# A two-layer graph network: layer 0's V accumulated by input tiles in eight PSUM banks, and the search for repeated edges moved behind it

**Profile.** One profiled execution on the slowest core, in us unless ns is written; L12 is line 12 of the kernel. 1 busy time (PEld: TensorE's weight loads), 2 busy tenths in 40 slices (PEclk: granted clock), 3 DMA queues, 4 the chain that ended last, 5 costly groups with the idle time before them and its releaser, 6 DMA issues.

```text
span 495.2 us, 7723 instructions
## 1 busy us (share of the span) xinstructions
PE 449.8 (91%) x2718; PEld 422.5 (85%) x2718; DVE 352.3 (71%) x759; ACT 249.3 (50%) x566; POOL 215.9 (44%) x180
## 2 busy tenths in 40 slices
PE   3999999999999999999999999988799999618892
PEld 3999888999999999899999988868699999617881
DVE  4798778786444458888888884677677777738836
ACT  4654444454333334676676664406466666616421
POOL 7111125476442262687778772000047877830000
PEclk9999999999999999999999999999899999957897
DMA  8899964334343498333333334991000000036003
GB/s 269 305 262 213 411 233 127 106 115 128 125 127 128 127 293 233 49 38 45 43 44 45 43 44 140 287 415 62 0 3 1 2 2 1 1 112 270 1 0 129
DMA packets 26896, 61.64 MB, mean 124 GB/s; under 512 B 13168, under 2 KB 14576, under 8 KB 26352
## 3 DMA queue, kind: packets, MB, share of 16 engines
q1 hardware_dynamic: 14416, 54.78, 32.6%
q0 software_dynamic: 12448, 6.46, 9.8%
HBM read 51.81 MB, written 9.40 MB: 124 GB/s over the span
## 4 chain that ended last, share of the span: by engine, by line
PE 67%; POOL 11%; DVE 10%; DMA 4%; issue 4%; ACT 2%; SPq 1%; DVEq 0%; POOLq 0%; ACTq 0%
PE psum L1088 20%; PE psum L1090 20%; PE psum L1089 19%; POOL tab_score L500 11%; PE psum L1203 3%; PE psum L1124 2%; DMA w_raw<-in_w_stream 2%; DVE p L1019 2%; DMA sc<-tab_score 1%; DMA tab_score<-score_e,idx 1%; DVE sc L1014 1%; DVE w_lo L736 1%; PE psum L1300 1%; DVE at_lo L1027 1%; DVE stats L918 1%
## 5 line engine op out<-in xcount | busy, mean ns | idle before, releaser
L484 POOL DMA_INDIRECT tab_count<-same,idx x51 | 84.5, 1656 | 35.6 <-DMA tab_count<-same,idx 24.0
L466 POOL DMA_INDIRECT tab_mask<-wedge,idx x51 | 54.4, 1067 | 94.5 <-DMA tab_mask<-wedge,idx 73.2
L500 POOL DMA_INDIRECT tab_score<-score_e,idx x51 | 59.0, 1157 | 73.0 <-SPq L402 57.5
L736 DVE TENSOR_TENSOR w_lo<-w_raw,w_hi 128x1024 fp32r<-128x1024 f32 x55 | 67.7, 1232 | 21.3 <-ACT w_hi L512 21.1
L1088 PE MATMUL psum<-xT_hi,w_hi 128*128 128x384 f32 x192 | 66.7, 348 | 8.3 <-DVE w_lo L777 6.5
L1300 PE MATMUL psum<-lr_hi,onehot 128*128 128x260 f32 x306 | 73.4, 283 | 0.0
L1301 PE MATMUL psum<-lr_lo,onehot 128*128 128x260 f32 x306 | 73.3, 282 | 0.0
L1090 PE MATMUL psum<-xT_hi,w_lo 128*128 128x384 f32 x192 | 65.6, 342 | 0.0
L1089 PE MATMUL psum<-xT_lo,w_hi 128*128 128x384 f32 x192 | 65.6, 341 | 0.0
L512 ACT ACTIVATE w_hi<-w_raw 128x1024 fp32r<-128x1024 f32 x55 | 57.8, 1052 | 10.2 <-DMA w_raw<-in_w_stream 8.3
L1300 PEld LDWEIGHTS psum<-lr_hi,onehot 128*128 128x128 f32 x306 | 57.9, 189 | 0.0
(11 more groups left out here) (203 smaller groups left out, 1070.7 us busy)
## 6 DMA issues: line engine op xcount, KB each, us to landing
w_raw<-in_w_stream SPq DMA_DIRECT2D x60, 512.0 KB, 3.7
tab_score<-far SPq DMA_DIRECT2D x2, 2304.0 KB, 15.8
src_row<-in_srcL SPq DMA_DIRECT2D x1, 3264.0 KB, 13.5
dst_row<-in_dstL SPq DMA_DIRECT2D x1, 3264.0 KB, 19.9
sc<-tab_score SPq DMA_DIRECT2D x4, 768.0 KB, 9.2
xT_raw<-in_xT SPq DMA_DIRECT2D x4, 384.0 KB, 4.9
xn<-in_x SPq DMA_DIRECT2D x1, 1536.0 KB, 17.0
xn<-in_bo POOLq DMA_DIRECT2D x3, 512.0 KB, 14.3
```

The lines of the kernel that those rows point to most:

```text
L466: eng.indirect_dma_start(tab_mask[i], bass.IndirectOffsetOnAxis(ap=idx0[:, t:t + 1].bitcast(U32), axis=0), wedge[:, t:t + 1], None).then_i ...
L484: eng.indirect_dma_start(tab_count[t % 2], bass.IndirectOffsetOnAxis(ap=idx1[:, t:t + 1].bitcast(U32), axis=0), same[:, t:t + 1], None, co ...
L500: eng.indirect_dma_start(tab_score[t % 2], bass.IndirectOffsetOnAxis(ap=idx1[:, t:t + 1].bitcast(U32), axis=0), score_e[:, NT + t, :], Non ...
L736: eng.tensor_tensor(w_slot(w_lo, wo_lo, down_lo, g), w_raw[:, g % RAW, :], w_slot(w_hi, wo_hi, down_hi, g).bitcast(F32), ALU.subtract).the ...
```

**Old kernel.**

| what | value |
|---|---|
| median of 3 executions | 499.26 us (495.97, 499.26, 503.16) |
| the profiled execution | 496.99 us, its span 495.2 us |
| TensorE busy, share of the span | 449.8 us, 91% |
| VectorE, ScalarE, GpSimd busy | 352.3, 249.3, 215.9 us |
| chain that ended last | TensorE 67%, GpSimd 11%, VectorE 10%, DMA 4% |
| mask scatters (51) | first starts at 29.8 us, last at 168.6 us |
| count scatters (51) | first starts at 177.9 us, last at 296.1 us |
| score scatters of layer 1 in the chain | 367 to 438 us |

**Reference program.**

```python
# layer 0: x is 384 x 1024, every weight 1024 x 1024, 16 heads of 64
mask = full((N, N), -inf)
mask[src, dst] = softplus(edge_type_weights)[edge_type - 1]   # a repeated edge: the last one holds
mask[i, i] = w[3] where it is still -inf
q = x @ wq.T + bq;  k = x @ wk.T + bk;  v = x @ wv.T + bv
q2 = q @ wiq.T + biq;  k2 = k @ wik.T + bik;  v2 = v @ wiv.T + biv
out = softmax(q2 @ k2.T / 8 + mask) @ v2          # per head
x = layernorm(x + out @ wo.T + bo)
# layer 1: RMS norm, W_down (1024 x 256), Wl and Wr (256 x 256), a score per edge and head,
# softmax over the edges into each node, sum, W_up (256 x 1024)
x = layernorm(x + layer1(x))
```

**Patch.** The weights of V arrive by input tile: a chunk holds the rows of one input tile for all eight output tiles. TensorE adds each chunk's products into all eight banks, 24 matmuls of 128x384 as before, and V is evacuated once all eight chunks are in. x loads in five pieces (1, 1, 2, 2, 2 tiles) with the first chunks between them, and the small inputs behind these. The edge search starts behind the first chunk of V2 (with chunk 8 instead of chunk 1), and its groups are taken in the order 0, 6, 12, 1, 7, 13, ..., so that the three tables (18, 18 and 15 tiles now) fill level, without the lag of six steps. VectorE's preparation of keys (in the turn of chunk 1), the softplus of the edge weights and `edge_values` move into its loop over V's chunks, cut from the diff below.

```diff
 MASK_TABS = 3
-MASK_TILES = ET // MASK_TABS
-MASK_LAG = 6
+MASK_GROUPS = -(-EG // MASK_TABS)
+MASK_TILES = [GT * min(MASK_GROUPS, EG - MASK_GROUPS * i) for i in range(MASK_TABS)]
+GROUP_ORDER = [MASK_GROUPS * i + k for k in range(MASK_GROUPS) for i in range(MASK_TABS) if MASK_GROUPS * i + k < EG]
 NN = N * N
...
 V0, V2_, K0, K2_, Q0, Q2_, O0, DOWN, LR, UP, CHUNKS = 0, 8, 16, 24, 32, 40, 48, 56, 58, 59, 61
-XP = 4
+X_PIECES = [slice(0, 1), slice(1, 2), slice(2, 4), slice(4, 6), slice(6, 8)]
+X_PIECE = [0, 1, 2, 2, 3, 3, 4, 4]
 RAW = 3
...
 BQ, BK, BV, BIQ, BIK, RMSW = range(6)
+
+
+def evac_bank(g):
+
+    return g if g < V2_ else evac_number(g) % 2
...
         evac_lo = sem("evac_lo")
+        v_step = sem("v_step")
         proj_done = sem("proj_done")
...
-            if V2_ <= g < K0:
+            if g == V2_ - 1:
+                eng.wait_ge(proj_done, FT)
+            elif g < V2_:
+                eng.wait_ge(v_step, g + 1)
+            elif V2_ <= g < K0:
                 eng.wait_ge(v2_done, g - V2_ + 1 if g < K0 - 1 else FT + NT - 1)
...
-            for c in range(XP):
-                s = slice(2 * c, 2 * c + 2)
+            for c, s in enumerate(X_PIECES):
                 eng.dma_start(xT_raw[:, s, :], xT[:, s, :]).then_inc(x_loaded[c], 16)
...
                     eng.dma_start(w_raw[:, 0, HALF[1]], w_stream[0][:, HALF[1]]).then_inc(w_loaded[0], 16)
-                    eng.dma_start(ints[:], edges).then_inc(small_loaded, 16)
-                    eng.dma_start(w4[:], etw.partition_broadcast(P)).then_inc(small_loaded, 16)
-                    eng.dma_start(colv[:], cols).then_inc(small_loaded, 16)
-            load_chunk(1)
-            for g in range(2, CHUNKS):
+                if c == 1:
+                    load_chunk(1)
+                if c == 2:
+                    load_chunk(2)
+            eng.dma_start(ints[:], edges).then_inc(small_loaded, 16)
+            eng.dma_start(w4[:], etw.partition_broadcast(P)).then_inc(small_loaded, 16)
+            eng.dma_start(colv[:], cols).then_inc(small_loaded, 16)
+            for g in range(RAW, CHUNKS):
                 if g == V2_ + 1:
...
-            for step in range(MASK_TILES + MASK_LAG * (MASK_TABS - 1)):
+            for k in range(MASK_TILES[0]):
                 for i in range(MASK_TABS):
-                    k = step - MASK_LAG * i
-                    if not 0 <= k < MASK_TILES:
+                    if k >= MASK_TILES[i]:
                         continue
-                    t = MASK_TILES * i + k
-                    eng.wait_ge(idx_ready, t // GT + 1)
+                    t = MASK_TILES[0] * i + k
+                    eng.wait_ge(idx_ready, GROUP_ORDER.index(t // GT) + 1)
                     if k:
...
             for i in range(MASK_TABS):
-                eng.wait_ge(mask_put[i], 16 * MASK_TILES)
+                eng.wait_ge(mask_put[i], 16 * MASK_TILES[i])
             eng.wait_ge(v2_lo_ready, 6)
...
                 eng.wait_ge(proj_done, n + 1)
-                eng.activation(dst, bank[n % 2][:, 0:N], ACT.Identity, bias=bias).then_inc(evac_hi, 1)
+                eng.activation(dst, bank[evac_bank(g)][:, 0:N], ACT.Identity, bias=bias).then_inc(evac_hi, 1)
...
                 for i in range(GT):
-                    t = GT * j + i
+                    t = GT * GROUP_ORDER[j] + i
                     ins = eng.activation(eq_copy[:, j % 2, i, :], eq[:, j % 2, i, :], ACT.Copy, accum_out=same[:, t:t + 1])
...
-            for c in range(XP):
-                s = slice(2 * c, 2 * c + 2)
+            def x_hi(c):
+
+                s = X_PIECES[c]
                 eng.wait_ge(x_loaded[c], 16)
                 eng.activation(xT_hi[:, s, :], xT_raw[:, s, :], ACT.Copy).then_inc(xhi_ready, 1)
-                if c < 2:
-                    eng.wait_ge((half_loaded, w_loaded[0])[c], 16)
-                    eng.activation(w_hi[:, 0, HALF[c]], w_raw[:, 0, HALF[c]], ACT.Copy) \
-                       .then_inc((half_hi_ready, w_hi_ready)[c], 1)
+
+            x_hi(0)
+            for c in range(2):
+                eng.wait_ge((half_loaded, w_loaded[0])[c], 16)
+                eng.activation(w_hi[:, 0, HALF[c]], w_raw[:, 0, HALF[c]], ACT.Copy) \
+                   .then_inc((half_hi_ready, w_hi_ready)[c], 1)
             for g in range(1, AHEAD):
+                x_hi(g)
                 split(g)
-
-            eng.wait_ge(softplus_in, 1)
-            eng.activation(sp[:, 1, :], sp[:, 0, :], ACT.Exp, scale=-1.0).then_inc(act_step, 1)
-            eng.wait_ge(act_step, 1)
-            eng.activation(sp[:, 2, :], sp[:, 1, :], ACT.Ln, bias=1.0).then_inc(softplus_log, 1)
+            for g in range(V0, V2_):
+                if AHEAD + g < len(X_PIECES):
+                    x_hi(AHEAD + g)
+                if g < V2_ - AHEAD:
+                    split(g + AHEAD)
+                if g == V0 + 2:
+                    eng.wait_ge(softplus_in, 1)
+                    eng.activation(sp[:, 1, :], sp[:, 0, :], ACT.Exp, scale=-1.0).then_inc(act_step, 1)
+                    eng.wait_ge(act_step, 1)
+                    eng.activation(sp[:, 2, :], sp[:, 1, :], ACT.Ln, bias=1.0).then_inc(softplus_log, 1)
             eng.wait_ge(small_loaded, 48)
+            split(V2_)
+            split(V2_ + 1)
             for g in range(V0, V2_):
-                split(g + AHEAD)
                 evac(g, a_hi[:, g - V0, :], colv[:, BV, g - V0:g - V0 + 1])
-                if g >= V0 + 2:
-                    count_same(g - V0 - 2)
+            split(V2_ + 2)
             for g in range(V2_, K0):
                 split(g + AHEAD)
-                count_same(g - V0 - 2)
+                if g > V2_:
+                    count_same(g - V2_ - 1)
             for i, g in enumerate(range(K0, K2_)):
...
                 evac(g, a_hi[:, g - K0, :], colv[:, BK, g - K0:g - K0 + 1])
-                if g - V0 - 2 < EG:
-                    count_same(g - V0 - 2)
+                count_same(g - V2_ - 1)
             eng.wait_ge(tab_filled, 16 * MASK_TABS)
...
                 split(g + AHEAD)
+                if g - V2_ - 1 < EG:
+                    count_same(g - V2_ - 1)
                 evac(g, k2_hi[:, g - K2_, :], colv[:, BIK, g - K2_:g - K2_ + 1])
...
                 eng.wait_ge(evac_hi, n + 1)
-                eng.scalar_tensor_tensor(out=dst, in0=bank[n % 2][:, 0:N], scalar=bias, in1=hi.bitcast(F32),
+                eng.scalar_tensor_tensor(out=dst, in0=bank[evac_bank(g)][:, 0:N], scalar=bias, in1=hi.bitcast(F32),
                                          op0=ALU.add, op1=ALU.subtract).then_inc(evac_lo, 1)
...
                     return
-                s = slice(GT * j, GT * j + GT)
+                s = slice(GT * GROUP_ORDER[j], GT * GROUP_ORDER[j] + GT)
                 b = bank[6 + j % 2][:, 0:GT * P].rearrange("p (t e) -> p t e", t=GT)
...
-            for c in range(XP):
-                s = slice(2 * c, 2 * c + 2)
+            def x_lo(c):
+
+                s = X_PIECES[c]
                 eng.wait_ge(xhi_ready, c + 1)
...
                                   ALU.subtract).then_inc(xlo_ready, 1)
-                if c < 2:
-                    eng.wait_ge((half_hi_ready, w_hi_ready)[c], 1)
-                    eng.tensor_tensor(w_lo[:, 0, HALF[c]], w_raw[:, 0, HALF[c]], w_hi[:, 0, HALF[c]].bitcast(F32),
-                                      ALU.subtract).then_inc((half_lo_ready, w_lo_ready)[c], 1)
...
+            x_lo(0)
+            for c in range(2):
+                eng.wait_ge((half_hi_ready, w_hi_ready)[c], 1)
+                eng.tensor_tensor(w_lo[:, 0, HALF[c]], w_raw[:, 0, HALF[c]], w_hi[:, 0, HALF[c]].bitcast(F32),
+                                  ALU.subtract).then_inc((half_lo_ready, w_lo_ready)[c], 1)
+            for g in range(1, AHEAD):
+                x_lo(g)
+                split(g)
             for g in range(V0, V2_):
-                split(g + AHEAD)
-                if g >= V0 + 2:
-                    dedupe(g - V0 - 2)
+                if AHEAD + g < len(X_PIECES):
+                    x_lo(AHEAD + g)
+                if g < V2_ - AHEAD:
+                    split(g + AHEAD)
+                if g == V0 + 1:
+                    eng.wait_ge(small_loaded, 48)
...
+                if g == V0 + 3:
...
+                if g == V0 + 4:
+                    edge_values()
+            split(V2_)
+            split(V2_ + 1)
+            for g in range(V0, V2_):
                 evac(g, a_lo[:, g - V0, :], a_hi[:, g - V0, :], colv[:, BV, g - V0:g - V0 + 1])
-                if g == V0:
-                    edge_values()
+            split(V2_ + 2)
             for g in range(V2_, K0):
                 split(g + AHEAD)
-                dedupe(g - V0 - 2)
+                if g > V2_:
+                    dedupe(g - V2_ - 1)
             def v2_add(i):
...
                 split(g + AHEAD)
-                dedupe(g - V0 - 2)
+                dedupe(g - V2_ - 1)
                 if 3 <= i < 7:
...
                 split(g + AHEAD)
```

(77 more changed lines are left out.)

**Effect.** The kernel now needs 0.57% more time.

The kernel after takes 502.18 us (median of 20 executions, 498.54 to 503.64); the kernel before, timed beside it, 499.68 us (20 executions, 495.97 to 504.31). The ratio is 1.0057, with a 95% interval of 1.0034 to 1.008: about 3 us slower, clear of noise, and outside the forecast range of 493 to 500 us. The profiled execution took 501.61 us, its span 499.7 us at a mean TensorE clock of 0.954, against 495.2 us at 0.967. That of the kernel before, 496.99 us, was one of its faster ones, so the two traces stand 4.5 us apart where the medians stand 2.5.

What follows compares the result with a forecast made beforehand. The prediction took TensorE to bound the kernel where the change acts. It summed 2.7 - 0.5 + 0.3 = 2.5 us off 499.3 and forecast 496.5 us, range 493.0 to 500.0.

Steps and rivals of the forecast that it cites:

- The start gains 2.7 us and gives 0.5 back to the slow clock: Start of V: 0.9 us earlier start and two vanished gaps give 2.7 us; extra work at half speed costs 0.5 us.
- the gaps of 0.98 and 0.82 us: TensorE's idle times after its first matmul, for a piece of x and a bank of V's; both were to go.
- the turn from V to V2: Between V and V2: should cost under 0.5 us, because the evacuations follow the banks through the last chunk.
- the sum: Whole kernel: 2.7 - 0.5 + 0.3 = 2.5 us off 499.3, or off the middle of its scattered runs.
- The other case: After the first matmul: the slow-clock stretch shortens for want of a gap, gaining a microsecond or two.
- V2 and K go on as before, with the search moved into them: V2 and K: VectorE takes 5.5 us in four K chunks, a lag of some 3 us that the second bank just holds.
- The way to the slower side: In K: VectorE's lag passes the slack, TensorE stops in four chunks, 4 us lost with a broken clock, 502 us.
- The mask scatters leave the path alone: Mask scatters, level in three tables: should end near 140 us instead of 168, with nothing on the path waiting for them.
- The 0.3: Term of 0.3 us added to the forecast gain, with no place in the kernel stated for it.

**Why the prediction was wrong.**

The main cause, shown: the change makes TensorE reach V2 9.4 us earlier (40.9 instead of 50.4 us), but the weight chunks of V2 come no earlier, because the DMA is then behind with table fills. Chunk 12, which is loaded three chunks ahead of its use, could be split at 55.4 us after the change and at 55.6 us before it. VectorE holds the search for repeated edges behind that chunk's subtraction, TensorE's key rows need the search, and TensorE stood for 5.4 us and lost another 2.2 us to the lower clock in the next chunk (6.9 us instead of 4.8 to the following key rows). With the two 2.3 MB fills of the score tables issued ahead of chunks 16 and 18 instead of 12 and 13 the wait was gone and Q2 began 7.2 us earlier in the trace; the median went from 502.18 to 497.71 us, the ratio to the kernel before from 1.0057 to 0.999.

Point by point:

- *The start gains 2.7 us and gives 0.5 back to the slow clock.* Right in kind, too small: 4.5 us. The first matmul came at 5.47 us (5.6 forecast), the gaps of 0.98 and 0.82 us went, and the turn from V to V2 cost nothing. The clock was the mis-sized term: the sum took 0.5 us off, for a slow stretch of unchanged length. The other case, which the prediction named and did not count (the stretch shortens for want of a gap, worth a microsecond or two), is what came: 2.4 GHz at 9.8 us instead of 14.7, worth about 1.3 us (2.9 us less of work at 0.32 us a start instead of 0.173).
- *V2 and K go on as before, with the search moved into them.* This is the step that failed. The prediction priced TensorE and VectorE, put the cost of V2 at nothing, and took for granted that weights lie ready; V2 took 8.1 us more. It left out that work brought forward needs its bytes forward too. The figures were in the trace of before: ScalarE already waited for the DMA at chunk 12 (0.4 us), 13 (3.0) and 14 (1.3), so there was next to no slack to run ahead into. The search moved alone, V left as it was, shows it too: V2 begins 3.7 us earlier and takes 3.5 us longer, and the kernel took 501.99 us (0.9985 to 1.0069 of the kernel before, so in its time not clear of noise).
- *The way to the slower side.* The prediction named 502 us for the case that VectorE, given the search and V2's additions in K, lags there until TensorE stops. The time fits and the mechanism does not, so the match is luck. Once K had begun TensorE never waited in it; K and K2 grew by their seven groups of key rows and by nothing else. The reading under it was loose: the 34.4 of 39.5 us for V came from 20 to 59.5 us, which holds 9 us of V2. Over four chunks of K (102.1 to 121.5 us) VectorE was busy 18.6 of 19.4 us, nearly full but enough.
- *The mask scatters leave the path alone.* Right for the change (last start at 151.0 us, not 140, first use at 186.7). But the kernel before had almost no room there, about 1.6 us between the last table read and its first use; with the score fills later in the kernel before, VectorE waited 6.6 us for the masks and the time rose by 1.0% (0.5 to 1.5%). The changed kernel issued the last table read at 156.4 us and landed it within 7.9 us, some 22 us ahead of its first use. The sum did not count this room, scarce before the change and ample after it.
- *The sum.* The prediction added 2.7 - 0.5 + 0.3 = 2.5 us. The 0.3 has no source in it, and the turn from V to V2, put at a cost of under 0.5 us, is not taken off; 499.3 less 2.5 is 496.8, not 496.5. None of this matters beside V2. At the start of Q2: 4.5 gained, 8.1 lost in V2, +3.5 us; the two traces differ by one more microsecond behind it. The medians differ by 2.5 us, and 0.57% of 499.7 is 2.8.

Below this lies why the DMA was behind: a trench of some 8 us in which it is busy and moves few bytes. Its rate falls to 34 GB/s for four microseconds even in the kernel before. Moving just two fills of 128 four-byte words in the changed kernel took the trench from 35 to 43 us to 60 to 65 us, where it shows again at 66 GB/s, and the kernel took 492.95 us, in one execution. Moving these with the wide fills of the same tables moved the trench and the key rows' wait alike (4.1 us at 73.8 us; 499.11 us, 0.5% under the kernel before). The backlog at chunk 12 thus has two parts, the 4.6 MB of score fills and the trench; moving either removes the wait at 60 us, and moving the count fills brings one back where they now stand. Not tried: both at once, or the narrow fills placed where no weights are due. Open as well is what VectorE's order is worth by itself: with the search put ahead of the subtraction the waits still summed to 5.4 us in the trace and Q2 began only 0.3 us earlier, yet the timed ratio to the kernel before was 0.9972 (0.9934 to 1.0011), clear below the change's 1.0034 to 1.008. The late weights are shown as a cause; that they are the whole of it is not.

**What to carry to other kernels.**

When a change lets a stage start earlier, ask of the trace when the stage's inputs land, and not only how long it computes: a split with even 0.4 us of DMA wait ahead of it says that the prefetch has no slack there. An engine that takes its work in program order hands a late load on: here a subtraction for a chunk three ahead stood before a search that TensorE needed at once, and TensorE waited for weights that it did not yet use. Fills for a later stage can be moved away from loads that are due, but look first at who else uses the DMA at the new place: the same move took 4.5 us off the median of the changed kernel and made the kernel before 1% slower.

**What the hardware showed that was not expected.**

- Two DMAs of 512 bytes, 128 packets of 4 bytes each, took 13.9 us (median) from issue to landing where they were issued apart from the wide fills, with other loads ahead of them on the queue. Wherever they were put, in all nine traces, the DMA moved 27 to 112 GB/s over 4 to 5 us soon after, at a busy share between 0.57 and 1.2. The Trainium skill ("DMA: Bandwidth & Descriptors", Specifications) says that a transfer under 512 B is done as a read-modify-write and misses the line rate. No trace here shows the read-modify-write itself; they show the low rate, and that 1 KB of such words moved it (355 GB/s from 35 to 40 us without them, 103 with them).
- The granted clock rose to 2.4 GHz 4.3 us after the first matmul when nothing interrupted it, and 8.2 us after it, 5.0 after the end of a gap of 0.98 us, in the kernel before. A stand of 5.4 us dropped it to 1.2 GHz, and the stretch of 5 us in which TensorE went on had a mean of 0.55 (the number before the last two):

```profile
60.00:65.00 5.00, 4.87 (x15) 4.14 (x16) 1.76 (x3) 1.06 (x1) 1.06 (x1) 0.55 1.02 416
```

  Shorter stands went both ways: after one of 2.65 us (search ahead of the subtraction) the mean from 85 to 90 us was 0.66, after one of 1.7 us (search moved alone) it stayed at 1.00.
- What was still to be moved, and not the moment of issue, set the landing: chunk 12 issued 8.7 us earlier was usable 0.1 us earlier, with a fill of 2.3 MB on the queue ahead of it both times.
